# Token stage of a vision block: one product of each group's last doubling on ScalarE, B and z turned ahead of and between x, z of two early doublings in PSUM

**Profiler page.** The page is one execution under the profiler, slowest core; times in us unless marked ns, Lnnn a source line. Parts: engine busy times, 40 slices in busy tenths (PEclk is TensorE's granted clock), DMA queues, the critical chain, the costliest instruction groups (busy, mean ns, idle before and its releaser), DMA issues. The chain is left out here.

```text
span 912.2 us, 19462 instructions
## 1 busy us (share of the span) xinstructions
PE 800.3 (88%) x7195; PEld 692.9 (76%) x7195; DVE 627.2 (69%) x1345; ACT 459.2 (50%) x973; POOL 509.1 (56%) x650
## 2 busy tenths in 40 slices
PE   3246447999999999999898899999999999999898
PEld 3245446677777677777565778999999999999687
DVE  6999545788888989888753695664564564663276
ACT  4111121577766666666654233565665665664332
POOL 1999232335454446665455754367777777755500
PEclk9565777799999999999986699999999999999999
DMA  9222269765676566656302301356676666653482
GB/s 308 91 68 52 66 142 181 97 91 85 103 100 100 85 100 89 90 84 84 50 15 68 110 2 50 93 136 149 124 156 148 125 159 144 124 113 38 56 270 93
DMA packets 107524, 96.69 MB, mean 106 GB/s; under 512 B 30024, under 2 KB 104616, under 8 KB 107432
## 3 DMA queue, kind: packets, MB, share of 16 engines
q1 hardware_dynamic: 91640, 73.92, 38.8%
q0 software_dynamic: 15360, 21.15, 13.7%
q10 hardware_dynamic: 432, 0.39, 0.2%
HBM read 40.99 MB, written 28.65 MB: 76 GB/s over the span
## 5 line engine op out<-in xcount | busy, mean ns | idle before, releaser
L1720 PE MATMUL bank<-xt,split 128*128 128x320 f32 (+4 forms) x1440 | 237.4, 322 | 2.8 <-DVE xt L1863 1.4
L1720 PEld LDWEIGHTS bank<-xt,split 128*128 128x128 f32 (+1 forms) x1440 | 215.8, 179 | 14.8 <-issue 3.7
L926 DVE TENSOR_REDUCE mx<-bank 128x2 f32<-128x512 f32 x256 | 164.6, 685 | 41.2 <-PE bank L1110 40.7
L1949 DVE TENSOR_TENSOR hf<-bank,sg 128x320 f32<-128x320 f32 (+5 forms) x123 | 63.6, 517 | 149.5 <-ACT sg L1841 147.7
L856 ACT ACTIVATE pr<-bank 128x512 f32<-128x512 f32 x256 | 139.6, 598 | 40.5 <-PE bank L1114 39.4
L2005 POOL DMA_INDIRECT sum_scratch<-yb,sum_row x80 | 127.3, 1591 | 55.8 <-ACT yb L1820 36.6
L1751 PE MATMUL bank<-split,hid 128*128 128x256 f32 (+1 forms) x1008 | 125.6, 283 | 3.5 <-ACT yb L1820 3.5
L1751 PEld LDWEIGHTS bank<-split,hid 128*128 128x128 f32 (+1 forms) x1008 | 122.0, 189 | 4.2 <-ACT yb L1820 3.7
L1841 ACT ACTIVATE sg<-bank 128x320 f32<-128x320 f32 (+5 forms) x123 | 56.7, 461 | 131.6 <-PE bank L1720 125.0
L1996 POOL DMA_INDIRECT xg<-y_scratch,sum_row x80 | 86.3, 1079 | 55.5 <-issue 19.8
L1110 PE MATMUL bank<-split 48*128 48x256 f32 x512 | 103.1, 316 | 15.3 <-DVE mx L926 9.7
(11 more groups left out here) (219 smaller groups left out, 1336.0 us busy)
## 6 DMA issues: line engine op xcount, KB each, us to landing
split<-raw SPq DMA_DIRECT2D x189, 128.0 KB, 4.8
raw<-in_L_ffn_w_gate_dram SPq DMA_DIRECT2D x16, 352.0 KB, 3.7
raw<-in_L_ffn_w_up_dram SPq DMA_DIRECT2D x16, 352.0 KB, 4.2
sum_scratch<-zero SPq DMA_DIRECT2D x1, 4736.0 KB, 17.4
h_scratch<-h_out SPq DMA_DIRECT2D x32, 128.0 KB, 2.7
y_scratch<-y SPq DMA_DIRECT2D x16, 256.0 KB, 3.0
raw<-in_L_ffn_w_down_dram SPq DMA_DIRECT2D x16, 256.0 KB, 4.7
out_dram<-h_tok SPq DMA_DIRECT2D x7, 512.0 KB, 2.9
```

What stands on the lines that cost most here:

```text
L926: nc.vector.tensor_reduce(mx[:, :, 2 * j + k], psum[S1B + k].rearrange("p (t s) -> p t s", t=QT), AX.X, ALU.max).then_inc(s1_max, 1)
L1720: last = mm(psum[bank + q % 2][0:FW[f], 0:cw], gu[:, l, dt, g, f * P:f * P + FW[f]], x_view(i, r)[:, dt, c0:c0 + cw], start=(m == 0), stop ...
L1949: TT(hf[0:FW[f], q % 2, 0:cw], psum[UB + q % 2][0:FW[f], 0:cw], sg[0:FW[f], q % 2, 0:cw], ALU.mult).then_inc(hf_ready, 1)
```

**Starting point.**

| what | value |
|---|---|
| time, median of 3 | 913.78 us |
| the profiled execution's own time | 913.92 us |
| its span | 912.2 us |
| busy: TensorE / VectorE / ScalarE / GpSimd | 88% / 69% / 50% / 56% |
| token stage | 0 to about 115 us |
| VectorE, 24 to 96 us | busy 5.6 to 5.9 of every 6 us |
| TensorE, 30 to 96 us | busy 1.6 to 4.9 of every 6 us |
| first x turned / last z copied | 11.78 / about 21.8 us |
| `w_low` doublings: first, second, third begins | 19.30 / 21.16 / 24.14 us |
| last sum of the second doubling, 512 elements | 22.48 us, 1.62 us long |
| first group begins, last group's g product ends | 30.84 / 103.9 us |
| granted TensorE clock, slices of 22.8 us from 0 | in tenths: 9565 for the first 91 us, 7777 for the next 91 |

**Reference program.**

```python
dt = exp(log_dt); A = -exp(inv_A_real) + 1j * A_imag
dtA = A * dt[:, None]
dA = (1 + dtA / 2) / (1 - dtA / 2)
V = exp(log(dA)[:, :, None] * arange(256))          # powers of dA
K = 2 * einsum('chn,hnl->chl', C * B[None], V).real # C is x
```

**Change tried.** Each group's last doubling (16 pairs, 32 to 64 powers) is split. VectorE keeps the product by the real part of z and writes it to PSUM; ScalarE makes the product by the imaginary part, as 16 scaled copies of 2 x 32 elements, one for each pair, with the scale read per partition. VectorE makes the g product between, then one sum and one difference of 512 elements. The turns go in the order B, z0, x0, x1, z1, x2 to x4, z2, x5 to x7, z3. ScalarE copies z_1 and z_2 to PSUM after all turns, and the second and third doubling of `w_low` read them there and write their first product there. Both groups' z are set ahead of `w_low`, and the first product of g goes to banks 4 and 7.

```diff
-        CP_B = NCB + 2
-        Z_COPIED = CP_B + 3 * (KP // 2)
+        ORDER = ["B", "z0", "x0", "x1", "z1", "x2", "x3", "x4", "z2", "x5", "x6", "x7", "z3"]
+        AT = {name: n for n, name in enumerate(ORDER)}
+        COPIES = list(itertools.accumulate({"B": 2, "z": 3, "x": 1}[name[0]] for name in ORDER))
+        ALL_COPIED = COPIES[-1]
...
+        w_v = sb("w_v", [P, 2, GP, LB // 2])
+        g3_ps = bank_all.rearrange("p (b n) -> p b n", b=8)[:, 4:8:3, 512 - C * GP:512]
+        z1_ps = psum[6][:, 0:3 * J].rearrange("p (i j) -> p i j", i=3)
+        z2_re, z2_im = psum[4][:, 192:192 + J], psum[7][:, 192:192 + 2 * J].rearrange("p (i j) -> p i j", i=2)
...
         @block.scalar
...
+            act.wait_ge(tr_copied, ALL_COPIED)
+            A_(z1_ps, z_all[:, 1], ACT.Copy).then_inc(z_low_ready, 1)
+            A_(z2_re, z_all[:, 2, 0], ACT.Copy).then_inc(z_low_ready, 1)
+            A_(z2_im, z_all[:, 2, 1:3], ACT.Copy).then_inc(z_low_ready, 1)
+
+            def set_z(g):
                 if g >= 2:
                     act.wait_ge(w_ready, g - 1)
-                A_(z_ps[g % 2][:], z_all[:, KW:KW + 4, :, js], ACT.Copy).then_inc(zc_ready, 1)
+                    act.wait_ge(g192_ready, g)
+                A_(z_ps[g % 2][:], z_all[:, KW:KW + 4, :, bass.ts(g, GP)], ACT.Copy).then_inc(zc_ready, 1)
...
+            def by_imaginary(g):
+
+                act.wait_ge(half_ready, g + 1)
+                for j in range(GP):
+                    last = A_(w_v[:, :, j], w_pow[:, g % 2, :, j, 0:LB // 2], ACT.Copy,
+                              scale=z_all[:, K64 - 1, 1, g * GP + j:g * GP + j + 1])
+                last.then_inc(turned_ready, 1)
+
-            set_up(0)
-            set_up(1)
+            set_z(0)
+            set_z(1)
+            set_w(0)
+            set_w(1)
+            by_imaginary(0)
             weights.split_high(act)
             for g in range(NG):
+                if g + 1 < NG:
+                    by_imaginary(g + 1)
                 copy_out(g)
                 if g + 2 < NG:
-                    set_up(g + 2)
+                    set_z(g + 2)
+                    set_w(g + 2)
 
         @block.vector
...
             for k in range(KW):
                 m = 1 << k
-                dve.wait_ge(tr_copied, CP_B + (3 if k < 2 else 6))
+                n = 2 * J * m
                 shape = [P, 2, J, m]
...
+                if k == 0:
+                    dve.wait_ge(tr_copied, COPIES[AT["z0"]])
+                    zr, zi, t = z_all[:, 0, 0], z_all[:, 0, 2:0:-1], w_t[:, :, :, 0:m]
+                else:
+                    dve.wait_ge(z_low_ready, 2 * k - 1)
+                    if k == 2:
+                        dve.wait_ge(zc_ready, 2)
+                    zr, zi = (z1_ps[:, 0], z1_ps[:, 2:0:-1]) if k == 1 else (z2_re, z2_im[:, ::-1])
+                    t = t_ps[:, 0:n].rearrange("p (r j l) -> p r j l", r=2, j=J)
+                link(times(w_low[:, :, :, m:2 * m], w_low[:, :, :, 0:m], zr.unsqueeze(1).unsqueeze(3).to_broadcast(shape),
+                           zi.unsqueeze(3).to_broadcast(shape), t, w_u[:, :, :, 0:m]))
...
-                for k, m in STEPS:
+                for k, m in STEPS[:2]:
...
+                dve.nop().then_inc(half_ready, 1)
+                k, m = STEPS[2]
+                shape = [P, 2, GP, m]
+                by_real = t_ps[:, 0:2 * GP * m].rearrange("p (r j l) -> p r j l", r=2, j=GP)
+                ch.tick(TT(by_real, w[:, :, :, 0:m], z_ps[b][:, k - KW, 0].unsqueeze(1).unsqueeze(3).to_broadcast(shape),
+                           ALU.mult))
                 dve.wait_ge(g128_ready, g + 1)
                 shape = [P, 2, C, GP]
-                t4 = t_ps[:, 0:512].rearrange("p (r c j) -> p r c j", r=2, c=C)
+                t4 = g3_ps.rearrange("p r (c j) -> p r c j", c=C)
...
+                dve.nop().then_inc(g192_ready, 1)
+                dve.wait_ge(turned_ready, g + 1)
+                ch.tick(TT(w[:, 0, :, m:2 * m], by_real[:, 0], w_v[:, 1], ALU.add))
+                link(TT(w[:, 1, :, m:2 * m], by_real[:, 1], w_v[:, 0], ALU.subtract))
                 dve.nop().then_inc(w_ready, 1)
...
         @block.gpsimd
...
-            pool.wait_ge(tr_copied, Z_COPIED)
+            pool.wait_ge(tr_copied, ALL_COPIED)
...
         @block.tensor
...
+            b_turned()
+            z_turned(0)
+            pe.wait_ge(x_loaded, 64)
+            x_turned(0)
+            x_turned(1)
+            z_turned(1)
+            for n in range(2, 5):
+                x_turned(n)
+            z_turned(2)
+            for n in range(5, NCB):
+                x_turned(n)
+            z_turned(3)
+            pe.wait_ge(tr_copied, ALL_COPIED)
```

More of the change, by code:

```diff
@@ L110, in make_tokens @@
         start_ready = sem("start_ready")
+        z_low_ready, half_ready, turned_ready = sem("z_low_ready"), sem("half_ready"), sem("turned_ready")
+        g192_ready = sem("g192_ready")
         zc_ready = sem("zc_ready")
@@ L156, in _, with b_copy, x_copy, z_copy @@
             A_(a_exp[:], a_raw[:], ACT.Exp).then_inc(exp_ready, 1)
-            for n in range(NCB):
-                act.wait_ge(tr_ready, n + 1)
-                A_(g_all[:, :, 2 * n:2 * n + 2, 0].rearrange("p r c j -> p c r j"),
[L160 to L168, removed]
+            def b_copy():
+                act.wait_ge(tr_ready, AT["B"] + 1)
+                for r in range(2):
+                    A_(w_low[:, r, :, 0], psum[AT["B"] % 4][:, r * J:(r + 1) * J], ACT.Copy,
+                       scale=-2.0 if r else 2.0).then_inc(tr_copied, 1)
+            def x_copy(n):
+                at = AT[f"x{n}"]
+                act.wait_ge(tr_ready, at + 1)
+                A_(g_all[:, :, 2 * n:2 * n + 2, 0].rearrange("p r c j -> p c r j"),
+                   psum[at % 4].rearrange("p (c r j) -> p c r j", c=2, r=2), ACT.Copy).then_inc(tr_copied, 1)
+            def z_copy(q):
+                at = AT[f"z{q}"]
+                act.wait_ge(tr_ready, at + 1)
+                v = psum[at % 4].rearrange("p (k r j) -> p k r j", k=2, r=2)
                 k2 = slice(2 * q, 2 * q + 2)
@@ L172, in _, with set_w @@
                 A_(z_all[:, k2, 2], v[:, :, 1], ACT.Copy, scale=-1.0).then_inc(tr_copied, 1)
-            act.wait_ge(tr_copied, Z_COPIED)
-            def set_up(g):
-                js = bass.ts(g, GP)
+            b_copy()
+            z_copy(0)
+            x_copy(0)
+            x_copy(1)
+            z_copy(1)
+            for n in range(2, 5):
+                x_copy(n)
+            z_copy(2)
+            for n in range(5, NCB):
+                x_copy(n)
+            z_copy(3)
+            act.wait_ge(tr_copied, ALL_COPIED)
[3 more added lines that the diff above has]
+            def set_z(g):
                 if g >= 2:
                     act.wait_ge(w_ready, g - 1)
-                A_(z_ps[g % 2][:], z_all[:, KW:KW + 4, :, js], ACT.Copy).then_inc(zc_ready, 1)
+                    act.wait_ge(g192_ready, g)
+                A_(z_ps[g % 2][:], z_all[:, KW:KW + 4, :, bass.ts(g, GP)], ACT.Copy).then_inc(zc_ready, 1)
+            def set_w(g):
+                js = bass.ts(g, GP)
                 if g == 0:
@@ L246, in _ @@
                 m = 1 << k
-                dve.wait_ge(tr_copied, CP_B + (3 if k < 2 else 6))
+                n = 2 * J * m
                 shape = [P, 2, J, m]
-                link(times(w_low[:, :, :, m:2 * m], w_low[:, :, :, 0:m],
-                           z_all[:, k, 0].unsqueeze(1).unsqueeze(3).to_broadcast(shape),
-                           z_all[:, k, 2:0:-1].unsqueeze(3).to_broadcast(shape), w_t[:, :, :, 0:m], w_u[:, :, :, 0:m]))
+                if k == 0:
[9 more added lines that the diff above has]
+                           zi.unsqueeze(3).to_broadcast(shape), t, w_u[:, :, :, 0:m]))
             dve.nop().then_inc(low_ready, 1)
@@ L312, in _, with bank_free, b_turned, x_turned @@
             pe.wait_ge(ident_ready, 1)
[L313 to L316, removed]
+            def bank_free(at):
+                if at >= 4:
+                    pe.wait_ge(tr_copied, COPIES[at - 4])
+                return psum[at % 4]
+            def b_turned():
+                bank = bank_free(AT["B"])
+                pe.wait_ge(par_loaded, 64)
+                for r in range(2):
+                    src = b_rows[:].rearrange("j (m r) -> j r m", r=2)[:, r]
+                    last = nc.tensor.transpose(bank[:, r * J:(r + 1) * J], src, ident[:])
+                last.then_inc(tr_ready, 1)
+            def x_turned(n):
+                bank = bank_free(AT[f"x{n}"])
                 for c in range(2):
@@ L320, in _, with z_turned @@
                         src = x_rows[:, 2 * n + c].rearrange("j (m r) -> j r m", r=2)[:, r]
-                        last = nc.tensor.transpose(psum[n % 4][:, q * J:(q + 1) * J], src, ident[:])
+                        last = nc.tensor.transpose(bank[:, q * J:(q + 1) * J], src, ident[:])
                 last.then_inc(tr_ready, 1)
[L323 to L329, removed]
```

(16 more changed lines are left out.)

**After the run.** Change in run time: -0.6%.

With the change the kernel takes 908.74 us, the median of 19 runs; the kernel before took 915.46 us in 19 runs beside them. The ratio of the two is put at 0.994, 95% interval 0.9925 to 0.9955, so about 5.5 us less (4.1 to 6.9 by the interval; the two medians differ by 6.7). The profiled execution took 909.45 us, its span is 907.6 us.

A forecast was written before the change was run, and what follows sets the result against it. VectorE was taken to set the token stage's end, with later stages moving along. From 913.8 us, 8 for the groups and 3.5 for the start came off and 1.3 came back: 903.6 us, range 899 to 911.

The forecast's parts named there:

- The groups were to give 8 us: Token stage's eight groups: VectorE's split last doubling saves 1.17 us each, about 1.0 us after waiting, 8 us over all.
- how long ScalarE takes: Last doubling: sixteen scaled copies at an estimated 0.2 us take 3.2 to 3.5 us, adding 0.1 to 0.2 us waiting per group.
- The strongest way to the other side: ScalarE's per-partition-scale copies overlap badly: 0.35 us each, 5.6 us for sixteen, 2.3 us waiting, about 918 us; slower given 0.05.
- What VectorE saves without the wait: Group's last doubling on VectorE: 3.64 us falls to 2.47 us, 1.17 us less per group if ScalarE's copies finish in time.
- The start: Token stage before the first group: faster early doublings and earlier turns, less copies to PSUM, together save 3.5 us.
- The doublings: Early doublings beside GpSimd's first products: PSUM operand saves about 3.0 us on the 1024-element one, 0.9 us on the sum ahead.
- The earlier turns: Start: B and z turned early end the copies some 1.5 us sooner; PSUM copies take back about half a microsecond or more.
- GpSimd as the next limit: Groups: GpSimd needs 8.1 us per group, becoming nearly as slow as VectorE, but it started ahead.
- What the later stages give back: Attention onward: TensorE's clock may give back 1 or 2 us, as less time passes before attention; 1.3 us in the sum.
- The sum: Whole kernel: 913.8 less 8 for groups and 3.5 for the start, plus 1.3 given back, makes 903.6 us.

**Why the prediction was right in its direction and wrong in its size.**

**The main cause of what was measured.** VectorE sets the end of the token stage, and the change shortened its path twice: by about 4 us at the start, and by 0.32 to 0.34 us in each of the eight groups (period 9.16 to 8.82 us), 2.6 us in all (73.28 to 70.66 us). The groups were to give 8 us. What took the rest is a wait of 0.77 us per group, 6.2 us over the stage, for ScalarE's sixteen scaled copies. With this wait taken away (copies of twice the size and half as many, or a constant as their scale) the groups lasted 65.9 us, 7.3 to 7.4 us less than before.

**The step that failed: how long ScalarE takes.** The forecast put a copy of 64 elements at an estimated 0.2 us, from eight plain copies of 128 that came 0.23 us apart, so 3.2 to 3.5 us for sixteen against 3.3 us in which VectorE is busy elsewhere, with 0.1 to 0.2 us of waiting. Measured: 0.240 us apart, 3.93 us for sixteen, 0.77 us of waiting, against about 3.1 us in which VectorE works at its two other products. The forecast had no term for the operand that holds the scale. With one constant as scale, so without the product by z, the same sixteen copies took 2.45 us (0.147 us apart), the wait was gone and the period fell to 8.20 us; the kernel took 904.69 us, 0.988 of before. With the scale per partition but eight copies of 128 elements, of which half of the products use a wrong scale, they took 2.44 us, the period was again 8.20 us, and the kernel took 903.76 us, 0.984 of before. So the 0.240 us are 0.147 us of a plain copy and 93 ns for the scale. The estimate of 0.2 us was too high for the one and left out the other; with plain copies it would have erred to the safe side. The strongest way to the other side in the forecast named just this, an own scale that keeps copies from overlapping well; it had the right mechanism and, at 0.35 us a copy, too much of it.

The Trainium skill has this cost ("ScalarE: Activation LUTs", section "What ACT_TABLE_LOAD costs"): about 186 ns plus 0.833 ns an element with immediate scale and bias, about 93 ns more for each `[128,1]` operand, and an overlap of about 93 ns back to back. The traces agree: an estimate from these figures is 239 and 332 ns for one copy of 64 elements, where the medians are 242 and 332 ns, and 3.9 us for sixteen, where 3.93 us were measured. That estimate would have shown the wait ahead of time.

**What VectorE saves without the wait: nearly right.** The forecast had 1.17 us per group. The last doubling and the g product, from the first product of 1024 to the next group, took 5.87 us (61.58 to 67.45) and take 5.41 us (57.94 to 63.35), 4.65 without the wait: 1.2 us less. Of the 0.77 us, though, only 0.62 can be had: where the copies are hidden the period is 8.20 us, and the step from the g product to the sum still costs 0.15 us. The two doublings ahead of them grew by 0.12 us (58.29 to 61.58 before, 63.35 to 66.76 after), most likely by the semaphore step added at their end, which the forecast left out.

**The start: about right, but not by its sum.** The forecast had 3.5 us. Its own terms (3.0 and 0.9 us for faster doublings, 1.5 us for turns that end sooner, half a microsecond or more back for the copies to PSUM) add up to as much as 4.9 us, so that 3.5 came near is partly luck. The trace after shows 2.8 us (30.84 to 28.06), but there the first work on the stage's parameters began 1.2 us late; three runs with the new start and parameters as early as before began their first group at 26.66 to 27.02 us, 3.8 to 4.2 us earlier. The doublings gave what was forecast: the third took 3.76 us from its begin to the first group where it took 6.70, the last sum of the second 0.69 us where it took 1.62, 3.9 us together. The earlier turns gave little beyond that. GpSimd began 1.2 to 1.5 us earlier, but the second doubling now waits for all turns and for the copy of its z to PSUM (1.6 to 1.8 us of waiting), and began at 20.86 to 21.22 us where it had begun at 21.16. So this copy and wait took back nearly all of the 1.5 us, not half a microsecond. With the groups as before and only the start changed, the groups ended 2.9 us earlier and the kernel took 0.9966 of before (0.9931 to 1.0001).

Both parts of the new start are needed. With z back in SBUF and the rest kept, VectorE and GpSimd slowed each other again: 2.15 to 2.28 us an operation of 1024 instead of 1.21 to 1.23, and GpSimd's 1.66 to 2.25 us instead of 1.25 to 1.27, and the first group began 1.9 to 2.2 us later. With the old order of turns it began 1.5 to 1.8 us later, as the copies to PSUM then come later too. The Trainium skill ("SBUF — State Buffer", section "Who interferes with whom") says that a VectorE instruction with two inputs from SBUF contends with a GpSimd instruction that reads SBUF, and one with at most one such input does not. These traces agree: one input moved to PSUM took the slow-down away from both engines.

**GpSimd as the next limit: right that it does not bind.** It needs 8.1 us a group and has a lead; with the wait gone the period was 8.20 us and no wait of VectorE for it stands in the profile.

**What the later stages give back: not settled.** The forecast had 1.3 us. From attention's first load to the end the profiled executions took 796.7 us before and 797.5 us after, 0.8 us more; but the same stretch took 797.6 to 804.8 us in the four kernels that undo a part of the change ahead of it, so one execution of each can't bear out 1.3 us. The granted clock from 115 to 180 us was 0.72 and 0.68 of full speed, means that lie between its levels of 1.2 GHz (0.5) and 2.4 GHz (1). That the clock gives time back there is not shown.

**The sum.** 913.8 - 8 - 3.5 + 1.3 = 903.6. With what was measured in place of each term: 2.6 from the groups, 4.0 from the start, 0.8 given back, so 5.8 us less, and the ratio of 0.994 is 5.5 us less. That the two lie so close is no proof of each term, since the ratio's interval spans 4.1 to 6.9 us less; the forecast's 10.2 lies outside it, and 5.4 of its us are the groups' (8 against 2.6).

**What to carry to other kernels.**

Where a second engine takes over a part, what counts is whether it is done when the first comes back: set its whole run of instructions against that gap, with the cost of one taken from a row of the same form, operands included. Small copies with a scale per partition pay here mostly per copy and per operand (0.187 of 0.240 us), and little per element; fewer and larger ones, or a constant where the arithmetic allows it, can make the difference between hidden and exposed. And a gain shown in a stage should be read between two marks within it (first group to last), as the landing of the first transfers moves every later mark.

**What was not expected of the hardware.**

- A scale read per partition costs a ScalarE copy about 90 ns (332 against 239 to 242 ns for 64 elements), and none of it overlaps: the distance from copy to copy grew by 93 ns (0.147 to 0.240 us).
- Doubling the elements of a copy from 64 to 128 added only (2.44 - 0.39) / 7 - 0.240 = 0.053 us to that distance, 0.83 ns an element (0.39 us is the duration of the last of the eight).
- An operation of VectorE with two inputs from SBUF and one of GpSimd that run at the same time are both drawn out: VectorE's took 2.15 to 2.28 us instead of 1.23 (1024 elements), GpSimd's 1.66 to 2.25 us instead of 1.27 (512). With one of VectorE's inputs in PSUM neither is.
- The same parameter loads, issued at the same times, were used from 4.41 us on in one execution and from 5.91 us on in another, 1.5 us apart.
